# Routing by value replacement, regrouped attention scores, and a staged start in a transformer block with a mixture of experts

## What was changed

The change acts in five places.

1. Attention scores. Before, each of a head group's five score groups held blocks with and without a diagonal, and went through VectorE and then ScalarE. After, two of five groups hold only the diagonal blocks (VectorE, two operations), two hold wide blocks and one the rest (ScalarE, one operation each). ATT is laid out by head and key tile. The product with V starts when the whole head group is ready, and moves from slots (3, 5, 6, 5) to (5, 6, 7, 7).
2. Routing. Marks come from `match_replace` in place of `max_index` and comparisons with an index. The exponent takes the maximum as its bias. Weights go into the row undivided and negated, with their sum beside them (a row has 162 numbers in place of 161). The count matrix has 2^22 on its diagonal, so a chosen expert's position carries the mark, and `max` over them gives the slots. Each expert's list has room for all 8192 tokens, of which the first 1280 are read.
3. Start. The constants arrive in three groups with a semaphore each, each waited for where it is first used.
4. Expert stage. Two small VectorE operations per expert divide the weights.
5. Final stage. VectorE adds the two halves of the four rows (TensorE did); eight banks rotate in place of four, and the steps of one batch lie further apart.

```diff
-    slots = nc.dram_tensor("slots", [NE * CAP, ROW], FP32, kind="Internal").ap()
-    slots_v = slots.rearrange("(e c p) r -> e p c r", p=P, c=CT)
+    slots = nc.dram_tensor("slots", [NE * NTOK, ROW], FP32, kind="Internal").ap()
+    slots_v = slots.rearrange("(e n p) r -> e p n r", e=NE, p=P)[:, :, 0:CT, :]
...
-            for dst, src in consts[0::2]:
-                sp.dma_start(dst, src, allow_slow_non_contiguous=True).then_inc(const_in, 16)
+            for dst, src in first_sp:
+                sp.dma_start(dst, src, allow_slow_non_contiguous=True).then_inc(first_in, 16)
+            for dst, src in qkv_sp:
+                sp.dma_start(dst, src, allow_slow_non_contiguous=True).then_inc(qkv_in, 16)
+            for dst, src in rest_sp:
+                sp.dma_start(dst, src, allow_slow_non_contiguous=True).then_inc(rest_in, 16)
...
+            nc.gpsimd.affine_select(out=EARLIER[:, :], in_=EARLIER[:, :], compare_op=ALU.not_equal, fill=TAKEN_MARK, base=0,
+                                    pattern=[[-1, P]], channel_multiplier=1).then_inc(setup_pool, 1)
+            nc.gpsimd.tensor_scalar(CARRY[:, :], IOTA_E[:, :], float(NTOK), None, ALU.mult).then_inc(setup_pool, 1)
+            last_slot = pool.to_reg(NE * NTOK - 1)
...
             def mask_group(b, s):
 
                 hg, j = divmod(s, 5)
+                if j not in DIAGONAL:
+                    return
+                h = DIAGONAL.index(j)
                 dve.wait_ge(sc_ready, SLOTS * b.n + s + 1)
                 if j == 0:
                     after(dve, pv_done, 4 * b.n + hg - 1)
-                src = SC[:, 2 * (s % 2):2 * (s % 2) + 2, :]
-                dst = ATT[hg % 2][:, j, :, :]
...
+                for side in range(SIDES):
+                    last = nc.vector.scalar_tensor_tensor(
+                        out=att_diagonal(hg, side, h),
+                        in0=SC[:, 2 * (s % 2) + side, :].rearrange("p (k q) -> p k q", k=TILES),
+                        scalar=0.0, in1=CAUSAL[:, 0:P].unsqueeze(1).to_broadcast([P, TILES, P]),
+                        op0=ALU.max, op1=ALU.mult)
+                last.then_inc(relu_dve, 1)
...
-                    if e := due(b, s, DVE_AT["group_idx"]):
+                            nc.vector.max(GM8[:, t, :], GM[:, t, :])
+                        after(dve, ex_ready, e.n)
+                        nc.vector.tensor_scalar(NRMAX[:, :], RMAX[:, :], -1.0, None, ALU.mult).then_inc(nrmax_ready, 1)
+                        owed, last = True, None
+                    if e := due(b, s, DVE_AT["group_four"]):
+                        last = nc.vector.memset(GM8[:, :, TOPG:8], OUT_OF_REACH)
+                    if e := due(b, s, DVE_AT["group_mark"]):
                         for t in range(TILES):
-                            last = nc.vector.max_index(GI[:, t, :], GM8[:, t, :], GM[:, t, :])
...
+                            last = nc.vector.match_replace(GR[:, t, :], GM8[:, t, :], GM[:, t, :], OUT_OF_REACH)
+                    if e := due(b, s, DVE_AT["group_left"]):
+                        last = nc.vector.tensor_scalar(KG[:, :, :], GR[:, :, :], OUT_OF_REACH, -1e30, ALU.is_lt, ALU.mult)
...
-                    if e := due(b, s, DVE_AT["top_idx"]):
+                    if e := due(b, s, DVE_AT["top_four"]):
+                        last = nc.vector.memset(M8[:, :, TOPK:8], OUT_OF_REACH)
+                    if e := due(b, s, DVE_AT["top_mark"]):
                         for t in range(TILES):
-                            last = nc.vector.max_index(IX[:, t, :], M8[:, t, :], ML[:, t, :])
-                    if e := due(b, s, DVE_AT["top_eq"]):
-                        for t in range(TILES):
-                            last = nc.vector.tensor_tensor(
-                                EQE[:, t, :, :],
-                                IX[:, t, 0:TOPK].unsqueeze(1).to_broadcast([P, NE, TOPK]),
-                                IOTA_E[:, :].unsqueeze(2).to_broadcast([P, NE, TOPK]), ALU.is_equal)
+                            last = nc.vector.match_replace(MR[:, t, :], M8[:, t, :], ML[:, t, :], OUT_OF_REACH)
                     if e := due(b, s, DVE_AT["sel"]):
-                        after(dve, row_ready, 3 * e.n)
                         after(dve, counts_done, e.n)
-                        nc.vector.tensor_reduce(SEL[:, 0:TILES, :], EQE[:, :, :, :], AX, ALU.max
-                                                       ).then_inc(sel_ready, 1)
+                        nc.vector.tensor_scalar(SEL[:, 0:TILES, :], MR[:, :, :], OUT_OF_REACH, None, ALU.is_ge
+                                                ).then_inc(sel_ready, 1)
+                        dve.wait_ge(ex_ready, e.n + 1)
+                        last = nc.vector.scalar_tensor_tensor(out=WM, in0=MR[:, :, :], scalar=OUT_OF_REACH, in1=EX,
+                                                              op0=ALU.is_ge, op1=ALU.mult)
+                    if e := due(b, s, DVE_AT["weight_sum"]):
+                        nc.vector.tensor_reduce(ZW[:, :, :], EXWM[:, :, :, :], AX, ALU.add)
+                        last = nc.vector.scalar_tensor_tensor(
+                            out=ROWS[e.par][:, :, W_AT:W_AT + NE], in0=MR[:, :, :], scalar=OUT_OF_REACH, in1=WM,
+                            op0=ALU.is_lt, op1=ALU.subtract)
+                    if e := due(b, s, DVE_AT["row"]):
+                        nc.vector.scalar_tensor_tensor(
+                            out=ROWS[e.par][:, :, SUM_AT], in0=ZW[:, 0, :], scalar=SUM_EPS, in1=ZW[:, 1, :],
+                            op0=ALU.mult, op1=ALU.add).then_inc(row_ready, 1)
                         owed, last = owed or last is not None, None
                     if f := due(b, s, DVE_AT["pos"]):
...
+                            PB[:, :, :], LA[:, 0:TILES * NE].rearrange("p (t e) -> p t e", t=TILES),
                             CARRY[:, :].unsqueeze(1).to_broadcast([P, TILES, NE]), ALU.add)
-                        nc.vector.tensor_copy(TOTAL[:, :], LA[:, TILES * NE:(TILES + 1) * NE]).then_inc(pos_ready, 1)
...
-                    if f := due(b, s, DVE_AT["over"]):
-                        dve.wait_ge(pos_ready, f.n + 1)
-                        nc.vector.tensor_tensor(CARRY[:, :], CARRY[:, :], TOTAL[:, :], ALU.add)
-                        nc.vector.tensor_scalar(WSE[:, :], WS[:, :], SUM_EPS, None, ALU.add)
-                        nc.vector.tensor_scalar(OVER[:, :, :], POS[:, :, :], float(CAP), FAR, ALU.is_ge, ALU.mult)
-                        last = nc.vector.tensor_tensor(PB[:, :, :], POS[:, :, :],
-                                                       SLOT0[:, :].unsqueeze(1).to_broadcast([P, TILES, NE]),
-                                                       ALU.add)
-                    if f := due(b, s, DVE_AT["rws"]):
-                        after(dve, row_ready, 3 * f.n)
-                        nc.vector.reciprocal(RWS[:, :], WSE[:, :]).then_inc(rws_ready, 1)
-                        last = nc.vector.tensor_tensor(PO[:, :, :], PB[:, :, :], OVER[:, :, :], ALU.add)
-                    if f := due(b, s, DVE_AT["chosen"]):
-                        dve.wait_ge(sel_ready, f.n + 1)
-                        last = nc.vector.tensor_tensor(PV[:, :, :], PO[:, :, :], SEL[:, 0:TILES, :], ALU.mult)
                     if f := due(b, s, DVE_AT["slots8"]):
                         for t in range(TILES):
-                            last = nc.vector.max(D8[:, t, :], PV[:, t, :])
+                            last = nc.vector.max(D8[:, t, :], PB[:, t, :])
                     if f := due(b, s, DVE_AT["idx"]):
 
-                        nc.vector.tensor_scalar(IDX[f.par][:, :, :], D8[:, :, 0:TOPK], 1.0, None,
+                        after(dve, rows_sent[f.par], SENT * f.half)
+                        nc.vector.tensor_scalar(IDX[f.par][:, :, :], D8[:, :, 0:TOPK], TAKEN_MARK, None,
                                                        ALU.subtract).then_inc(idx_ready, 1)
...
             def relu_group(b, s):
 
                 hg, j = divmod(s, 5)
-                act.wait_ge(relu_dve, SLOTS * b.n + s + 1)
-                if j == 0:
+                if j in DIAGONAL:
+                    return
+                act.wait_ge(sc_ready, SLOTS * b.n + s + 1)
+                if j == WIDE[0]:
                     after(act, pv_done, 4 * b.n + hg - 1)
-                src = SC[:, 2 * (s % 2):2 * (s % 2) + 2, :]
-                dst = ATT[hg % 2][:, j, :, :]
-                if j < 4:
-                    lo = P if j < 2 else 2 * P
-                    src, dst = src[:, :, lo:512], dst[:, :, lo:512]
+                bank = 2 * (s % 2)
+                src = SC[:, bank:bank + 2, :]
+                if j in WIDE:
+                    nc.scalar.activation(att_wide(hg, WIDE.index(j)), src.rearrange("p a (k q) -> p a k q", k=2), ACT.Relu
+                                         ).then_inc(relu_act, 1)
                 else:
-                    src = src.rearrange("p a (h q) -> p (a h) q", h=2)[:, :, P:2 * P]
```

(122 more changed lines are left out.)

287 lines of the change are left out of this document (118 added, 169 removed).

## The computation

```python
# x: [16, 512, 128]; 16 heads of width 8; causal attention with relu in place of exp
h = layernorm(x, g1, b1);  x1 = x + h @ (sf_w * mask).T + sf_b
h = layernorm(x1, g2, b2)
att = relu(q @ k.T / sqrt(8)) * causal;  att /= att.sum(-1) + 1e-9
x2 = x1 + (att @ v) @ wo.T + bo
h = layernorm(x2, g3, b3)
x3 = x2 + relu(h @ ff1.T + ff1_b) @ ff2.T + ff2_b
x = layernorm(x + x3)                                  # no gain or bias
scores = softmax(x @ wg.T)                             # 32 experts in 8 groups of 4
keep the 4 groups with the highest maximum; of their experts the top 4
w = scores[top4] / (sum + 1e-9)
# each expert takes at most 1280 (1.25 * 8192 * 4 / 32) tokens, in token order
y = sum over chosen experts of w * (silu(x @ w1[e]) * (x @ w3[e])) @ w2[e]
z = (silu(x @ sw1) * (x @ sw3)) @ sw2                  # shared expert
out = layernorm(x + y + z)
```

## Baseline

| what | value |
|---|---|
| time, median of 3 runs (lowest, highest) | 1379.32 us (1371.39, 1386.19) |
| the profiled execution: its time, its span | 1373.54 us, 1371.6 us |
| PE busy / DVE busy / ACT busy / POOL busy | 1001.2 / 764.1 / 530.7 / 898.3 us |
| first TensorE instruction of the timeline | 21.36 us |
| last sequence's lists written, expert stage begins | about 867 us |
| expert stage: 320 indirect stores, each / from one to the next | 0.97 us / 1.28 us |
| last transfer before the final stage begins | 1290.86 us |
| final stage: from one batch's FRSTD to the next in the chain | 4.2 us |

### One profiled run, no edit

One profiled execution on the slowest core, in us unless ns is written; L12 is line 12 of the kernel. 1 busy time (PEld: TensorE's weight loads), 2 busy tenths in 40 slices (PEclk: granted clock), 3 DMA queues, 4 the chain that ended last, 5 costly groups with the idle time before them and its releaser, 6 DMA issues. The chain is left out here.

```text
span 1371.6 us, 21519 instructions
## 1 busy us (share of the span) xinstructions
PE 1001.2 (73%) x6736; PEld 564.0 (41%) x6736; DVE 764.1 (56%) x2789; ACT 530.7 (39%) x931; POOL 898.3 (65%) x1014
## 2 busy tenths in 40 slices
PE   1578877978887888888888540599787787882175
PEld 0224434434443443344344320477665665661021
DVE  4346786677777777777777540254443443331075
ACT  0356654554455455545545210233222222220033
POOL 4423455776777677667666667377777777777565
PEclk9999999999999999999999765799899899897598
DMA  2576776542544254334333111766446445331493
GB/s 56 140 197 182 186 203 163 164 118 85 141 114 122 85 143 111 111 101 113 112 102 112 55 61 53 202 187 193 122 129 180 118 139 168 111 92 36 143 379 117
DMA packets 232221, 183.30 MB, mean 134 GB/s; under 512 B 20934, under 2 KB 211528, under 8 KB 232112
## 3 DMA queue, kind: packets, MB, share of 16 engines
q1 hardware_dynamic: 123232, 96.29, 24.4%
q10 hardware_dynamic: 86352, 48.08, 12.9%
q0 software_dynamic: 22528, 37.56, 8.9%
HBM read 63.43 MB, written 97.81 MB: 118 GB/s over the span
## 5 line engine op out<-in xcount | busy, mean ns | idle before, releaser
L1080 POOL DMA_INDIRECT y<-OUTB,IDS x320 | 311.0, 972 | 116.6 <-issue 95.3
L719 ACT ACTIVATE ATT<-SC 128x512 f32<-128x512 f32 (+1 forms) x320 | 218.3, 684 | 302.0 <-DVE ATT L495 295.6
L349 POOL DMA_INDIRECT slots<-ROWS,IDX x256 | 257.6, 1006 | 68.6 <-issue 68.4
L495 DVE SCALAR_TENSOR_TENSOR ATT<-SC,CAUSAL 128x512 f32<-128x512 f32 (+1 forms) x320 | 184.1, 576 | 103.0 <-PE SC L861 102.4
L898 PE MATMUL O<-ATT,VONE 128*9 128x512 f32 (+3 forms) x2048 | 186.2, 460 | 0.3 <-ACT OSB L724 0.3
L861 PE MATMUL SC<-QS,KS 64*128 64x512 bf16 (+3 forms) x1024 | 130.5, 316 | 18.4 <-DMA KS<-KP 14.5
L1118 ACT ACTIVATE SH<-SC 128x256 f32<-128x256 f32 (+1 forms) x128 | 62.8, 490 | 205.2 <-PE LA L1229 152.3
L1237 PE MATMUL LC<-W,HT 128*128 128x128 f32 x384 | 63.7, 310 | 56.5 <-DVE HT L1171 56.5
L331 POOL TENSOR_TENSOR VE<-MV,EPS 128x4 f32<-128x4 f32 x64 | 13.3, 207 | 125.1 <-DVE MV L465 124.6
L861 PEld LDWEIGHTS SC<-QS,KS 64*128 64x128 bf16 x1024 | 34.6, 95 | 141.6 <-ACT ATT L719 64.4
L1237 PEld LDWEIGHTS LC<-W,HT 128*128 128x128 f32 x384 | 59.3, 218 | 79.0 <-DVE HT L1171 70.0
(11 more groups left out here) (173 smaller groups left out, 2023.4 us busy)
## 6 DMA issues: line engine op xcount, KB each, us to landing
LIST<-slots SPq DMA_DIRECT2D x32, 805.0 KB
slots<-FILL ACTq DMA_DIRECT2D x64, 322.0 KB, 4.4
y<-FILL ACTq DMA_DIRECT2D x32, 512.0 KB
Y<-y SPq DMA_DIRECT2D x16, 1024.0 KB, 9.6
QS<-QP SPq DMA_DIRECT2D x96, 128.0 KB
KS<-KP SPq DMA_DIRECT2D x96, 128.0 KB
W<-in_w_dram SPq DMA_DIRECT2D x96, 64.0 KB
slots<-FILL ACTq DMA_DIRECT2D x32, 161.0 KB
```

The lines of the kernel that those rows point to most:

```text
L349: pool.indirect_dma_start(out=slots[:, :], out_offset=bass.IndirectOffsetOnAxis(ap=IDX[f.par][:, tile, k:k + 1], axis=0), in_=ROWS[f.par][ ...
L495: nc.vector.scalar_tensor_tensor(out=dst, in0=src, scalar=0.0, in1=mask, op0=ALU.max, op1=ALU.mult).then_inc(relu_dve, 1)
L719: nc.scalar.activation(dst, src, ACT.Relu).then_inc(relu_act, 1)
L1080: pool.indirect_dma_start(out=y4[:, :], out_offset=bass.IndirectOffsetOnAxis(ap=IDS[q][:, tile:tile + 1], axis=0), in_=OUTB[q][:, tile, :] ...
```

## On the chip

The kernel now needs 4.0% less time.

The changed kernel takes 1324.65 us (median of 4 runs, 1321.71 to 1326.81) against 1380.98 us before in the same session: 56.3 us less, ratio 0.9598, 95% interval 0.9541 to 0.9656. The profiled executions span 1324.0 and 1371.6 us, 47.6 us apart.

What follows compares the result with a forecast made beforehand. TensorE and VectorE share the mid-sequence limit, TensorE's 38.6 us plus 1 to 2 us being the floor. Middle -48, start -9, last routing -3, experts 0, final stage -4 sum to -64 us: 1315 us, range 1275 to 1352.

Steps and rivals of the forecast that it cites:

- the middle: Middle of the sequence stage: 3 us saved on each of 16 sequences, -48 us.
- the ends: Outside the middle: start -9 us, draining the last routing -3 us, final stage -4 us.
- The step that failed: Sequence stage: TensorE's 38.6 us plus 1 to 2 us for shorter matmuls is the floor, so 3 us a sequence saved.
- The saving on VectorE itself: Sequence stage: VectorE loses index searches, index comparisons and capacity adds, 4 to 5 us a sequence in all.
- The rival of the forecast: Sequence stage: shorter matmuls and later product with V cost TensorE 4 us a sequence, giving 1385 us; no own chance stated.
- Start: Kernel start: first statistics, waiting until 14.45 us behind every constant, then need only x; -9 us.
- Way after the last scores: After the last sequence's scores: draining the last routing, -3 us.
- Final stage: Final stage: deeper rotation removes the wait for the reciprocal root, but VectorE gets another addition; -4 us.
- The expert stage: Expert stage: GpSimd issues the same 320 row stores, 0 us.

## Looking back

### Why the prediction was right in its sum and wrong in its main term

The forecast was 1315 us with a range from 1275 to 1352 us; 1324.65 us was measured. Direction and size held, but the sum was right by luck, because two errors met: far too much gain was forecast for the middle and far too little for the ends. The gain that was measured came mainly from the ends. The start, the way after the last scores and the final stage gave 37.2 of the 47.6 us between the profiled executions. With one of them at a time put back (the start by holding VectorE and GpSimd until all constants were there), 10.5, 10.9 and 12.8 us of these 37.2 returned.

**The middle of the sequence stage: forecast -48 us, measured -9.8 us in the profiled executions.** The step that failed read: TensorE's 38.6 us a sequence plus 1 to 2 us is the floor, "so I take 3 us a sequence". It turned busy time taken off VectorE into time off each of 16 sequences, and looked at no order of work. The saving on VectorE itself was close: 4 to 5 us a sequence were estimated, and 34.8 to 31.0 us, 3.8 us, measured in the late ones. (The forecast took a sequence before at 45.5 us, from the number of masks in 200 us; from start to start a late one takes 46.6 us.) The late sequences (6 to 15) fell from 46.6 to 44.4 us each, the first five, in which the pipeline fills, rose from 210.8 to 224.3 us together. With the new score groups the routing's 5 us of VectorE a sequence are worth nothing there: with the old routing put back alone a late sequence takes the same 44.4 us, at 36.0 instead of 31.0 us of VectorE.

What held the middle back was the order of work that the change itself brought, and this is the main cause of the outcome being no better than 56 us. The product with V now needs the whole score group and starts in slot 5, one slot after the last scores, so TensorE waits for ScalarE's relu of them: 23.0 us over the span, where it stood 0.3 us in all. The product ends in slot 7, but ScalarE's copy of it stayed in slot 6, so ScalarE stands still for 101.6 us (1.2 us before). Moving the product to slots 6 to 8 and the copy to slot 8, two entries in the lists of slots, took the kernel from 1324.65 to 1270.05 us, late sequences from 44.4 to 41.0 us on average and the first five from 224.3 to 204.0 us. Moving the copy alone took it to 1310.23 us, so with the copy moved the product's slots gave the larger part. The other way round, the old score groups with the new product slots took 1357.83 us against 1313.68 us with the old slots.

Half of what a late sequence gained by the two moves came with TensorE's clock. It was granted 0.96 in the late sequences of the changed kernel and 1.00 with both moved. In the kernel with only the copy moved, late sequences of both kinds stand side by side, 44.3 us at 0.96 and 42.6 us at 1.00.

By the Trainium skill, page "PSUM — Partial Sum Buffer", section "Engine vs sequencer instructions", the queues of ScalarE, VectorE and GpSimd are strictly first in, first out, and matmuls start in program order. The rows agree: ScalarE's later relus did not pass the waiting copy, whose 64 calls have 101.6 us of idle time before them.

**The rival of the forecast was near in size, not in mechanism.** It said that shorter matmuls and the later start of the product with V would cost TensorE 4 us a sequence. The place of the product and its copy did cost, 54.6 us or 3.4 us a sequence. But lateness was not the reason: one slot later still, with the copy moved too, is the faster kernel. And the shorter matmuls did not cost: a group of eight 128-column matmuls takes TensorE 0.39 to 0.40 us and a group of two 512-column ones 0.39 us, both at the full clock. With both entries moved, the new groups and routing need 40.6 to 41.6 us a sequence.

**The two parts do not add up.** The new routing alone brings the stretch between first and last score matmul from 712.4 to 689.6 us, the new groups alone to 701.7 us, both together 702.6 us. Added up, that would have been 33.5 us. (The start and the final stage were the changed ones in those mixed kernels; holding one or putting the other back moved this stretch by 1.2 us at most.) In the late sequences either one alone gives about 2 us of 46.6, and both together give no more; in the first five the new groups cost 9 us with the old routing and 13 us with the new. What limits a late sequence at 44.4 us on average with the old groups and the new routing was not found, and the old routing was not tried with the two slots moved.

**The ends: forecast -16 us, measured -37.2 us.** The places were right and every size too small.

- Start, forecast -9, measured -13.2 us: the first statistics run at 5.11 instead of 14.45 us, which is the forecast's 9 us. 4 us more came on the way to the first scores. GpSimd cleared three of the four stacks for Q and K before the first scores, 3.5 us each; now VectorE clears all four at 1.76 us each. The parts of Q and K are now sent alternately. Which of the two gave how much was not tried. Holding VectorE and GpSimd for all constants cost 10.5 us of it again.
- Way after the last scores, forecast -3, measured -11.6 us: with the old routing alone put back it is 97.0 us instead of 86.1. The forecast put it at 3 us without working it out. The steps from the counts to the slot indices went from seven scheduled slots (67 to 73) to four (66 to 69), and in the last sequence there is no other work to hide them.
- Final stage, forecast -4, measured -12.4 us: batches are 3.27 instead of 4.2 us apart. The forecast expected little, with VectorE at 26.3 of 40 us and the transfers at 373 GB/s. VectorE went to 35.8 of 40 us and the transfers to 389 GB/s, so neither had set the 4.2 us. Before, VectorE and GpSimd waited for each other in every batch around the reciprocal root: 19.5 us in all for the root, 22.9 us for its input. After, these waits are 1.1 and 0.7 us. With the old final stage put back alone, batches are again 4.2 us apart.

The expert stage was forecast unchanged, and is: 407.4 against 407.2 us for 320 stores.

The medians are 56.3 us apart and the profiled executions 47.6 us. Before, single runs lie between 1371.39 and 1386.19 us, and the profiled one (1373.54 us) was among the quick ones; in which stage the other 9 us fall is not known.

### What to carry to other kernels

In a software pipeline with fixed slots per engine, a step that moves on one engine must be followed on every engine that reads it: compare the slot tables of producer and consumer before pricing any operation. Price the first sequences, in which the pipeline fills, apart from the late ones: here the change made them 13.5 us longer and the late ones 2.2 us shorter each. Do not price a middle stage by the busy time taken off one of its engines; ask which wait ends last in each slot, and expect two changes that relieve the same engine not to add up. The short serial stretches at the start, after the last loop turn and at the end are where removed operations and waits count in full.

### What the runs showed of the hardware

- TensorE's granted clock is part of what the order of work costs. In the kernel with only ScalarE's copy of the product moved to slot 8, late sequences (6 to 15) come in two kinds with the same instructions: 44.3 us at a mean granted clock of 0.96 and 42.6 us at 1.00. The 0.96 is one stretch of 3.4 us at 1.2 GHz a sequence, the rest at 2.4 GHz. The changed kernel has such a stretch in every late sequence, the one with product and copy moved has none from 221 to 699 us. TensorE is busy 35.5 of 40 us in the window with the stretch and 33.8 of 40 us in the one without; what brings the fall was not tried. Windows of the kernel with only the copy moved:

```profile
400.00:440.00 40.00, 35.48 (x356) 18.89 (x355) 28.93 (x115) 20.40 (x31) 29.41 (x31) 0.96 0.42 124
440.00:480.00 40.00, 33.84 (x334) 18.32 (x336) 29.74 (x118) 22.68 (x34) 29.58 (x32) 1.00 0.45 131
```

- In the final stage the same addition of 128x512 numbers on VectorE took 663 ns before and 1297 ns on average after. What decides is which engine starts first. Where GpSimd's own 128x512 addition was already running, VectorE's took 1.46 us, against 0.66 us before, and GpSimd's kept its 1.26 us. Where VectorE's started first, it took 0.69 us and GpSimd's 1.77 us. GpSimd's reciprocal root went from 1018 to 1279 ns, and VectorE's small operation behind it (FSHIFT) from 1089 to 151 ns. So a part of VectorE's 35.8 busy us of 40 is standstill. Groups of the final stage before, the same after, then the two orders in the timeline after (start us, us):

```profile
L1181 DVE TENSOR_TENSOR Y<-Y 128x512 f32<-128x512 f32 x16 | 10.6, 663 | 52.0 <-DMA Y<-y 52.0
```

```profile
L1112 POOL TENSOR_TENSOR Y<-Y 128x512 f32<-128x512 f32 x16 | 21.7, 1355 | 9.9 <-DMA Y<-y 9.9
L1201 DVE TENSOR_TENSOR Y<-Y 128x512 f32<-128x512 f32 x16 | 20.8, 1297 | 50.7 <-DMA Y<-y 50.7
L1106 POOL TENSOR_TENSOR FRSTD<-FVE,NEGHALF 128x4 f32<-128x4 f32 x16 | 20.5, 1279 | 1.3
```

```profile
1264.22 0.69 DVE L1201 TENSOR_TENSOR Y<-Y 128x512 f32<-128x512 f32 x1 [1.99 <-DMA Y<-y]
1264.27 1.77 POOL L1112 TENSOR_TENSOR Y<-Y 128x512 f32<-128x512 f32 x1 [0.91 <-DMA Y<-y]
...
1282.79 1.26 POOL L1112 TENSOR_TENSOR Y<-Y 128x512 f32<-128x512 f32 x1
...
1283.14 1.46 DVE L1201 TENSOR_TENSOR Y<-Y 128x512 f32<-128x512 f32 x1
```

  The Trainium skill, page "SBUF — State Buffer", section "Who interferes with whom", names the one port pair that VectorE and GpSimd share as an exclusive lock. The rows agree: of two such additions the one that started second was the one that became longer, by 0.5 us on GpSimd and 0.8 us on VectorE.
